# A two-layer graph kernel on eight cores: a gated load queue, and several stages put in another order

**Trace summary.** How to read it: one execution, slowest core, us unless ns; L and a number is a source line. 1 busy time by engine, 2 the same in 40 slices (tenths; PEclk the granted TensorE clock), 3 DMA queues, 4 the chain that set the end, 5 groups by cost and what they waited for, 6 DMA issues and landing times.

```text
span 86.3 us, 1634 instructions; the slowest of 8 cores (84.4 to 86.3 us)
## 1 busy us (share of the span) xinstructions
PE 71.2 (82%) x416; PEld 36.6 (42%) x416; DVE 61.2 (71%) x114; ACT 62.0 (72%) x88; POOL 45.7 (53%) x103
## 2 busy tenths in 40 slices
PE   1997373996899999999999999999988999991100
PEld 0332222552455555555555555555535544450100
DVE  3030795999998979999979999844780551859650
ACT  0601929979999999999999979979932426769600
POOL 4550067168546350789888988989940000271620
PEclk9999999999999999999999999999999999999955
DMA  0969999999999999999999300000000000003043
GB/s 0 203 131 278 328 297 314 316 328 368 341 338 326 326 322 359 338 338 347 312 274 163 83 0 0 0 0 4 4 4 0 0 11 11 4 0 122 8 156 125
DMA packets 5718, 14.84 MB, mean 172 GB/s; under 512 B 708, under 2 KB 1860, under 8 KB 5572
## 3 DMA queue, kind: packets, MB, share of 16 engines
q1 hardware_dynamic: 5412, 14.31, 53.5%
q10 hardware_dynamic: 288, 0.34, 1.8%
HBM read 13.80 MB, written 0.85 MB: 170 GB/s over the span
## 4 chain that ended last, share of the span: by engine, by line
POOL 27%; issue 23%; ACT 19%; DVE 13%; DMA 8%; PE 5%; ACTq 1%; POOLq 1%; DVEq 1%
DMA adjT<-adjT_own 8%; POOL rstd L272 7%; ACT psum L334 7%; POOL w_lo L286 5%; POOL var_eps L268 5%; ACT sign L325 5%; ACT a_hi L355 4%; DVE bn L393 4%; POOL w_hi L283 4%; POOL w_raw L280 3%; ACT h_hi L346 2%; POOL nmr L275 2%; POOL minus_mean L269 2%; PE psum L496 2%; DVE h_lo L415 2%
## 5 line engine op out<-in xcount | busy, mean ns | idle before, releaser
L496 PE MATMUL psum<-a_hi,h_hi 128*128 128x416 f16 x104 | 35.2, 339 | 4.6 <-ACT h_hi L346 2.1
L497 PE MATMUL psum<-a_lo,h_hi 128*128 128x416 f16 x104 | 35.2, 339 | 0.0
L500 PE MATMUL psum<-a_hi,h_lo 128*128 128x416 f16 x104 | 21.9, 339 | 0.8 <-DVE h_lo L415 0.8
L334 ACT ACTIVATE psum<-x,nmr,rstd 128x512 f32<-128x512 f32 x26 | 19.3, 771 | 3.1 <-POOL nmr L275 3.1
L268 POOL TENSOR_SCALAR var_eps<-mv 128x2 f32<-128x2 f32 (+1 forms) x18 | 5.6, 313 | 28.6 <-DVE mv L399 14.4
L406 DVE SCALAR_TENSOR_TENSOR a_lo<-adjT,a_hi 128x832 f16<-128x832 f32 (+1 forms) x15 | 15.7, 1046 | 6.0 <-ACT a_hi L355 5.9
L415 DVE TENSOR_TENSOR h_lo<-psum,h_hi 128x1024 f16<-128x1024 f32 (+1 forms) x15 | 16.2, 1083 | 3.4 <-ACT h_hi L346 3.4
L393 DVE BATCH_NORM_STATS2 bn<-x 128x6 f32<-128x512 f32 x26 | 16.7, 682 | 1.9 <-DMA x<-x_own 1.9
L496 PEld LDWEIGHTS psum<-a_hi,h_hi 128*128 128x128 f16 x104 | 10.1, 98 | 14.5 <-issue 7.0
L355 ACT ACTIVATE a_hi<-adjT 128x832 f16<-128x832 f32 (+1 forms) x15 | 11.9, 794 | 5.1 <-DMA adjT<-adjT_own 5.1
L500 PEld LDWEIGHTS psum<-a_hi,h_lo 128*128 128x128 f16 x104 | 10.0, 98 | 9.4 <-issue 1.6
(11 more groups left out here) (53 smaller groups left out, 51.8 us busy)
## 6 DMA issues: line engine op xcount, KB each, us to landing
x<-x_own SPq DMA_DIRECT2D x11, 512.0 KB, 17.0
adjT<-adjT_own SPq DMA_DIRECT2D x11, 416.0 KB, 17.8
w_raw<-w SPq DMA_DIRECT2D x1, 1024.0 KB, 18.7
x<-x_own SPq DMA_DIRECT2D x3, 256.0 KB, 7.0
out<-rows_out SPq DMA_DIRECT2D x3, 256.0 KB, 2.2
adjT<-adjT_own SPq DMA_DIRECT2D x3, 208.0 KB, 8.5
bias<-b SPq DMA_DIRECT2D x1, 256.0 KB, 18.2
adjT<-adjT_own ACTq DMA_DIRECT2D x1, 208.0 KB, 6.8
```

The costliest lines, as they stand in the source:

```text
L334: nc.scalar.activation(h32[t % H_RING], x[:, t, :], ACT.Relu, bias=nmr[:, t:t + 1], scale=rstd[:, t:t + 1]).then_inc(h_made, 1)
L496: nc.tensor.matmul(g_acc[c], hi, a_hi[:, t % RING, :], start=(t == 0), stop=False)
L497: nc.tensor.matmul(g_acc[c], hi, a_lo[:, t % RING, :], start=False, stop=False)
L500: return nc.tensor.matmul(g_acc[c], h_lo[:, t % RING, c * P:(c + 1) * P], a_hi[:, t % RING, :], start=False, stop=(t == T - 1))
```

**Starting point.**

| | before |
|---|---|
| time, median of 3 runs | 87.52 us (87.44 to 87.91) |
| profiled execution: time, span of its slowest core | 87.5 us, 86.3 us |
| busy: TensorE, ScalarE, VectorE, GpSimd | 71.2, 62.0, 61.2, 45.7 us |
| DMA share, 10 to 20, 20 to 30, 30 to 40, 40 to 50 us | 0.99, 1.02, 1.00, 0.83 |
| ScalarE busy, 10 to 20, 20 to 30, 30 to 40, 40 to 50 us | 7.44, 9.72, 9.82, 9.72 us of 10 |
| matmuls of the tiles: 312 | 0.176 us apart when fed |

**Computes.**

```python
h = jnp.maximum(_layernorm(x, axis=-1), 0.0)
x = x + (adj @ (h @ weight) + bias)            # x: 3327 x 512, adj: 3327 x 3327, fp32
h = jnp.maximum(_layernorm(x, axis=-1), 0.0)
x = x + attention(h, adj)   # entries with adj != 1 are masked to -inf; the diagonal's score is 1e-7
```

**Change tried.** SyncE issues both halves of x tile 0, then x tile 1, then waits until x tile 0 has landed, and only then issues x tile 2 and all that follows. ScalarE issues adjT tile 0 alone. For tile 0 VectorE makes the fp32 h itself, and h_lo from it. In the last step the products with h_hi no longer wait for h_lo, and the four accumulators are finished by the h_lo products at the end. The conversion of g to fp16 halves moves behind the branch on ScalarE and VectorE. The ones of the last 10 tiles are counted in one operation; their sum and the flag's matmul move ahead, the matmul to before TensorE's branch. The second layer's h is written to PSUM.

```diff
 COUNTS = {4: (0, 2), 5: (2, 2), 6: (4, 2), 8: (6, 2), 9: (8, 2), 10: (10, 2), 12: (12, 2), 13: (14, 2)}
-LATE_COUNTS = [(16, 4), (20, 4), (24, 2)]
+LATE_COUNTS = [(16, 10)]
 CHUNKS = [*COUNTS.values(), *LATE_COUNTS]
...
         psum = ctx.enter_context(nc.psum_tensor("psum", [P, 8, BANK], F32))
+        own["h2_acc"] = [psum[:, bank, :] for bank in (2, 3, C)]
 
...
         unpacked = ctx.enter_context(nc.semaphore("unpacked"))
+        h2_kept = ctx.enter_context(nc.semaphore("h2_kept"))
         engines = (nc.sync, nc.gpsimd, nc.scalar, nc.vector, nc.tensor)
...
                     engine.wait_ge(stored[b], 16)
+            for b in range(len(BLOCKS) - 1):
+                ins = nc.vector.tensor_copy(own["h2"][:, b, :], own["h2_acc"][b])
+            ins.then_inc(h2_kept, 1)
+            for engine in engines:
+                engine.wait_ge(h2_kept, 1)
             for name in ("x1", "h2"):
...
         zeros = sb("zeros", [P, D], F16)
-        sign = sb("sign", [P, 4, R], BF16)
+        sign = sb("sign", [P, max(n for _, n in CHUNKS), R], BF16)
         ones_seen = sb("ones_seen", [P, len(CHUNKS)], F32)
...
         flag_acc = psum[0:1, 0, 0:1]
+        h2_acc = own["h2_acc"]
 
...
 
-        first_x_in = sem("first_x_in")
-        x_in = [None] + [sem(f"x_in{g}") for g in range(1, len(LOADS))]
-        assert LOADS[0] == (0, 1)
+        x_in = [sem(f"x_in{g}") for g in range(len(LOADS))]
         adj_in = [sem(f"adj_in{g}") for g in range(len(LOADS))]
...
         stat_done = sem("stat_done")
+        first_h_made = sem("first_h_made")
         h_made = sem("h_made")
...
 
+        def load_first_x(sp, half):
+            cols = HALF_COLS[half]
+            sp.dma_start(x[:, 0, cols], dram["x_own"][:, 0, cols]).then_inc(x_in[0], 16)
+
         def load_x(g):
...
             nc.sync.dma_start(x[:, first:first + n, :], dram["x_own"][:, first:first + n, :]).then_inc(x_in[g], 16)
-
-        def load_first_x(engine, half):
-            cols = HALF_COLS[half]
-            engine.dma_start(x[:, 0, cols], dram["x_own"][:, 0, cols]).then_inc(first_x_in, 16)
 
...
         def sync_loads(sp):
-            load_first_x(sp, 0)
+            for half in range(len(HALF_COLS)):
+                load_first_x(sp, half)
             load_x(1)
+            sp.wait_ge(x_in[0], 16 * len(HALF_COLS))
             load_x(2)
...
                 ring_free(t, n)
-                act.wait_ge(h_made, t + n)
+                act.wait_ge(h_made, t + n - 1)
                 bank, slot = C + t % H_RING, t % RING
...
 
-            load_first_x(act, 1)
             load_adj(0, act)
...
                                  scale=rstd[:, 0:1]).then_inc(h_hi_made, 1)
-            make_h(0)
             for s, (t, n) in enumerate(STEPS):
...
                     count_ones(act, COUNTS[s])
+
+        def act_rows(act):
             for c in range(C):
...
                                      scale=G_SCALE / (ADJ_SCALE * H_SCALE)).then_inc(g_hi_made, 1)
-
-        def act_rows(act):
             for b in range(LAST):
-                count_ones(act, LATE_COUNTS[b])
+                if b < len(LATE_COUNTS):
+                    count_ones(act, LATE_COUNTS[b])
                 act.wait_ge(stat_done, len(STEPS) + b + 1)
-                nc.scalar.activation(h2[:, b, :], x1[:, b, :], ACT.Relu, bias=nmr[:, T + b:T + b + 1],
+                nc.scalar.activation(h2_acc[b], x1[:, b, :], ACT.Relu, bias=nmr[:, T + b:T + b + 1],
                                      scale=rstd[:, T + b:T + b + 1]).then_inc(h2_made, 1)
...
             def x_spread(t):
-                if t == 0:
-                    dve.wait_ge(first_x_in, 16 * len(HALF_COLS))
-                else:
-                    dve.wait_ge(x_in[LOAD_OF[t]], 16)
+                dve.wait_ge(x_in[LOAD_OF[t]], 16 if t > 0 else 16 * len(HALF_COLS))
                 nc.vector.bn_stats(bn6[:, t, 0, :], x[:, t, :]).then_inc(spread_done, 1)
...
 
+            def first_h():
+                dve.wait_ge(stat_done, 1)
+                nc.vector.tensor_scalar(h32[0], x[:, 0, :], mv[:, 0, 0:1], rstd[:, 0:1], ALU.subtract, ALU.mult
+                                        ).then_inc(first_h_made, 1)
+
+            def first_h_low():
+                dve.wait_ge(h_hi_made, 1)
+                dve.wait_ge(first_h_made, 1)
+                nc.vector.scalar_tensor_tensor(out=h_lo[:, 0, :], in0=h32[0], scalar=0.0, in1=h_hi[:, 0, :],
+                                               op0=ALU.max, op1=ALU.subtract).then_inc(h_lo_made, 1)
+
             def h_low(s):
...
                 dve.wait_ge(h_hi_made, s + 1)
-                dve.wait_ge(h_made, t + n)
+                dve.wait_ge(h_made, t + n - 1)
                 nc.vector.tensor_tensor(h_lo[:, slot:slot + n, :], psum[:, bank:bank + n, :],
...
             x_variances(0)
-            spread_steps = 1
-            for s in range(len(STEPS)):
+            adj_low(0)
+            x_spread(1)
+            x_variances(1)
+            first_h()
+            x_spread(2)
+            first_h_low()
+            x_variances(2)
+            spread_steps = 1 + LEAD
+            for s in range(1, len(STEPS)):
                 ahead = range(spread_steps, max(spread_steps, min(len(STEPS), s + LEAD + 1)))
...
                 h_low(s)
+
+        def dve_rows(dve):
+            links = [0]
+
+            def linked(ins):
+                links[0] += 1
+                ins.then_inc(link, 1)
+                dve.wait_ge(link, links[0])
+
+            def add_product(b):
+                linked(nc.vector.scalar_tensor_tensor(out=x1[:, b, :], in0=product(b), scalar=1.0 / (G_SCALE * W_SCALE),
+                                                      in1=x1[:, b, :], op0=ALU.mult, op1=ALU.add))
+
+            def add_rows(b):
+                dve.wait_ge(h2_made, b + 1)
+                nc.vector.tensor_tensor(rows_out[:, b, :], h2_acc[b], x1[:, b, :], ALU.add).then_inc(rows_made[b], 1)
+
             for c in range(C):
...
                                                op1=ALU.subtract).then_inc(g_lo_made, 1)
-
-        def dve_rows(dve):
-            links = [0]
-
-            def linked(ins):
-                links[0] += 1
-                ins.then_inc(link, 1)
-                dve.wait_ge(link, links[0])
-
-            def add_product(b):
-                linked(nc.vector.scalar_tensor_tensor(out=x1[:, b, :], in0=product(b), scalar=1.0 / (G_SCALE * W_SCALE),
-                                                      in1=x1[:, b, :], op0=ALU.mult, op1=ALU.add))
-
-            def add_rows(b):
-                dve.wait_ge(h2_made, b + 1)
-                nc.vector.tensor_tensor(rows_out[:, b, :], h2[:, b, :], x1[:, b, :], ALU.add).then_inc(rows_made[b], 1)
-
             dve.wait_ge(bias_added, len(BLOCKS))
...
 
+            dve.wait_ge(act_counted, len(CHUNKS))
+            nc.vector.tensor_reduce(ones_of_row[:], ones_seen[:], AX.X, ALU.add).then_inc(ones_summed, 1)
             dve.wait_ge(product_done, LAST + 1)
...
             nc.vector.bn_aggr(mv[:, T + LAST, :], spread_acc).then_inc(var_done, 1)
-            dve.wait_ge(act_counted, len(CHUNKS))
-            nc.vector.tensor_reduce(ones_of_row[:], ones_seen[:], AX.X, ALU.add).then_inc(ones_summed, 1)
             add_rows(2)
...
                 nc.tensor.matmul(psum[:, 0, :], zeros[:, 0:P], zeros[:], start=True, stop=True)
-            for s, (t, n) in enumerate(STEPS[:-1]):
+            for s, (t, n) in enumerate(STEPS):
                 pe.wait_ge(h_hi_made, s + 1)
...
                 pe.wait_ge(h_lo_made, s + 1)
-                for k in range(t, t + n):
+                if s + 1 < len(STEPS):
+                    for k in range(t, t + n):
+                        for c in range(C):
+                            mm = times_low(k, c)
+                    mm.then_inc(tile_used, 1)
+                else:
                     for c in range(C):
-                        mm = times_low(k, c)
-                mm.then_inc(tile_used, 1)
-            t, n = STEPS[-1]
-            pe.wait_ge(a_lo_made, len(STEPS))
-            pe.wait_ge(h_lo_made, len(STEPS))
-            for c in range(C):
-                for k in range(t, t + n):
-                    times_high(k, c)
-                    mm = times_low(k, c)
-                mm.then_inc(g_done, 1)
+                        for k in range(t, t + n):
+                            mm = times_low(k, c)
+                        mm.then_inc(g_done, 1)
             pe.wait_ge(w_lo_made, C)
...
             mm.then_inc(product_done, 1)
+            pe.wait_ge(constants, 1)
+            pe.wait_ge(ones_summed, 1)
+            nc.tensor.matmul(flag_acc, ones_of_row[:], ones[:], start=True, stop=True).then_inc(ones_total, 1)
             pe.wait_ge(same_row_made, 2 * PARTS)
...
                              ).then_inc(parts_joined, 1)
-
-        def pe_flag(pe):
-            pe.wait_ge(constants, 1)
-            pe.wait_ge(ones_summed, 1)
```

(9 more changed lines are left out.)

**Effect.** Slower: a run takes 1.5% more time than it did.

| | before | after |
|---|---|---|
| time, median | 87.72 us (87.44 to 88.02) | 89.28 us (88.98 to 90.37) |
| ratio after to before | | 1.0149, 95% interval 1.0091 to 1.0208 |
| profiled execution: span of the slowest core; median of the eight | 86.3; 85.65 us | 88.2; 86.80 us |
| weight: us from issue to landing on the slowest core | 18.7 | 21.1 |

An execution runs in the faster or the slower of two states: medians are of all executions (the 90.37 us are of the slower state), ratios and traces of the faster ones alone, and of the one kernel whose trace is of the slower state only the times are used.

A forecast was written before the change was run, and what follows sets the result against it. The prediction took the start to be bound by adjT tile 0's landing, not by x. It summed 2.7 + 0.6 + 0.7 - 0.3 + 0.2 = 3.9 us, giving 83.6 us, range 82.2 to 85.6 us.

The forecast's parts named there:

- a way to a slower kernel: Early steps: held loads start some 2.5 us later, x tiles 2 to 4 reach VectorE late; about 88.6 us, slower 0.06.
- From about 20 us ... DMA is ahead: From about 20 us: ScalarE, GpSimd and TensorE nearly in balance, DMA ahead, so about 2.7 us reach the end.
- 2.7 of 3 us gained at step 1: Start: the new VectorE order lets step 1 begin near 11 us, 3 us earlier; about 2.7 us reach the end.
- The 9.92 us of the first matmul: Start of step 0 on TensorE before the change; expected about 8.0 us, at the warm-up's end, 1.9 us earlier.
- as soon as forecast: Start: adjT tile 0 expected at about 5.5 us, with only x tiles 0 and 1 and that tile in flight.
- 0.7 us from hiding VectorE's 2.38 us behind the branch: Before the first row addition: VectorE's 2.38 us move to when TensorE is busy; some 0.7 us gained.
- 0.2 from the flag's matmul: End: the flag's matmul goes ahead of the branch, but TensorE still has to branch; 0.2 us counted.
- 0.3 lost by the later conversion of g: At the end: the later conversion of g takes back about 0.3 us.
- The 0.6 us for not waiting for h_lo: Last step: its products need not wait for h_lo any longer, 0.59 us, counted as 0.6.

**Why the prediction was wrong.**

The prediction was 83.6 us, 3.9 us sooner than before; the kernel took 89.28 us, later by 1.56 us by the medians and by 1.3 us by the ratio of 1.0149.

**The main cause is SyncE's wait.** The forecast's sum had no term for it: that the held loads come too late was only named as a way to a slower kernel (88.6 us), with a chance of 0.06. While SyncE waits it issues nothing, adjT included. In the first 20 us each core moved 0.51 MB less than before (228 instead of 253.5 GB/s), and from 20 to 40 us the DMA engines were busy all the time in both kernels (335 to 337 GB/s), so 1.5 us of delay stays with every later load. With the wait alone taken out of the change the kernel took 0.9936 (0.9883 to 0.9990) of the time before instead of 1.0149: the wait costs 0.021, about 1.9 us. Put alone into the kernel before, it made that slower too, 1.0061 (1.0018 to 1.0104).

**"From about 20 us ... DMA is ahead" was used for the stretch before 20 us.** This is the step that failed. The prediction let 2.7 of 3 us gained at step 1 reach the end. Step 1 did start 1.9 us sooner, but at step 4 (tiles 4 and 5, the first pair) every core's ScalarE stood waiting for their adjT, which landed at 17.93 instead of 16.44 us, and step 4 was 0.74 us late. The kernel before had hardly any slack there: on all eight cores ScalarE took up these tiles 0.08 to 0.14 us after they landed, as in this line of its timeline, core 3:

```profile
17.76 0.90 ACT L355 ACTIVATE a_hi<-adjT 128x832 f16<-128x832 f32 x1 [0.20 <-DMA adjT<-adjT_own]
```

Step 4's h_hi started 2.79 to 3.32 us after that landing before the change, and 2.44 to 2.45 us after it on every core with the change, with SyncE's wait and without. So of any lead won at step 1 only some 0.3 to 0.9 us could pass step 4 while the loads land as before. Without the wait they land at 16.77 us and all eight cores wait for them: there step 1 is 1.4 us sooner than in the kernel before, step 4 0.4 us. By this reading no order of the engines' work at the start is worth much more than that while the loads keep their order and rate.

The way to a slower kernel that the prediction named was right in kind, later loads, but not in its place: it had x tiles 2 to 4 come too late for VectorE, and it was adjT tiles 4 and 5 for ScalarE, and the weight.

**The weight was left out.** GpSimd's share of the work hangs on the weight's landing, a late load with little slack: 37.50 instead of 35.83 us. GpSimd waited on all cores, up to 2.27 us, and the statistics and ScalarE behind it. It waited longest on core 2, the slowest: from step 4's h_hi to the tiles' end that core took 50.45 us. With the weight issued one pair sooner GpSimd waited on no core, and seven of the eight cores took 47.92 us for that stretch; but the time, 88.82 us, differs from 89.28 us by less than its uncertainty, so what the weight costs in time is not shown.

**One core was read as the kernel.** The 9.92 us of the first matmul belong to the slowest core; the median core started at 8.92 us. AdjT tile 0 was indeed 2.7 us sooner, but hardly for the reason given, that it shares the DMA engines with the loads that SyncE has queued: with those loads held and nothing else changed it landed at 6.71 instead of 7.32 us, and with the whole change but without the wait at 4.82 us. What brought it was that ScalarE issues it first, no longer behind half of x tile 0; that it came as soon as forecast was luck. Then h_hi hung on the statistics of x tile 0, which now landed 0.72 us later. So the first matmul came at 8.79 us, 0.13 us sooner instead of 1.9. With half of x tile 0 back on ScalarE's queue ahead of adjT tile 0, the wait kept, the ratio was 1.0049 (1.0004 to 1.0095).

**The branch: right about the move, blind to what moved with it.** The prediction expected 0.7 us from hiding VectorE's 2.38 us behind the branch, 0.2 from the flag's matmul, and 0.3 lost by the later conversion of g, 0.6 in sum. With the table load run early, the stretch from the tiles' end to the last rows is 0.8 us shorter than before, so the sum is about right; no run took its parts apart. But ScalarE's first activation in the new block brings a table load of 1.28 us, and with the conversion of g moved there it ran between the last tile and the first product. The Trainium skill ("ScalarE activation tables: per-element evaluation and per-set limits", Table sets in the compiler and the runtime) says that table loads are placed per block; the trace agrees, with one such load at the first activation of each of the two blocks in both kernels. Before, that load stood ahead of the counting of ones, behind which ScalarE on core 3 still idled 1.29 us. A one-column copy ahead of the wait for g took that stretch from 14.65 to 13.51 us and the ratio from 1.0149 to 1.0000 (0.9948 to 1.0051).

**The last step and the flag.** The 0.6 us for not waiting for h_lo are about right, it is 0.7 to 0.8: from step 4's h_hi to the tiles' end it takes 48.69 us before, 48.00 us with the change without SyncE's wait and 47.92 us with the change and the weight one pair sooner. The flag's matmul does not set the end: both kernels end 0.03 us after the landing of the last store.

In sum, the forecast missed by 5.2 us by the ratio. SyncE's wait makes up 1.9 of them, the exposed table load 1.1 to 1.3, and the lead of which 0.4 us instead of 2.7 passes step 4 even without the wait, 2.3. This is an estimate that adds effects measured one by one.

What stays open: from rows_last to the last store's landing it is 2.62 us before, 3.00 with the whole change and 2.83 without the wait. No run took that apart. Without the wait and without the exposed table load the change might bring some 1.9 us (1.0149 - 0.021 - 0.015 = 0.979 of the time before); that too is an estimate from two effects measured one by one, and no run had both.

**What to carry to other kernels.**

Where the DMA engines are busy for a long stretch behind it, an idle moment in the load queue is paid for by every later load; ask first which load far behind has the least slack, here a weight needed 30 us later. Before a lead at the start is counted, look for the first step at which an engine takes up its tile right as it lands: what is won ahead of it ends there. An early tile can be had sooner by a queue of its own, without holding the others back. Work moved across a branch takes its surroundings along: look what the first instruction of each engine in the new block has to bring, such as a table load, and let it come ahead of the wait.

**What the runs showed of the hardware.**

What stood ahead in the same queue decided when adjT tile 0 landed. That tile, issued by ScalarE behind half of x tile 0, landed at 7.3 us; issued by ScalarE alone it landed at 4.8 us, although SyncE issued one load after another (the kernel without the wait). X tile 0, in two halves of 128 KB, landed at 4.14 us with the halves issued by SyncE and ScalarE, adjT tile 0 behind one of them, and at 4.86 us with both issued by SyncE and adjT tile 0 at the head of ScalarE's queue. Whether that 0.72 us comes of the one queue or of adjT tile 0 moving beside it is not shown: in every run the one went with the other.

A wait of SyncE in the first 6 us stayed visible to the end of the loads: in the changed kernel the last adjT load landed 1.54 us later than before, without the wait 0.17 us later.
